# A DLRM tower on eight cores: another PSUM place for the fourth step of the pair interaction, and two unread products ahead of it

## The edit

`x_ps` and `sum_ps` become views of one tensor `side` of two whole banks. The left products of the fourth step (k = 3) are formed in `side` instead of in slot 0 of `left`; all later steps move by one slot, so that step 4 takes slot 0, step 5 slot 1, and so on. Step 3 no longer waits for anyone, step 4 waits for the reader of step 0, step 5 for the copy of step 1, step 6 for step 2, and step 7 for step 4. In front of step 3 TensorE forms two products of the 128 x 128 identity with 512 columns of `w` into a bank of `side`, which nobody reads. The slots of `h1`, `h2` and `y` move along.

```diff
--- before.py
+++ after.py
@@ -99,7 +99,11 @@
     return m, a + 2 * (n % 2)
 
 
+
 NLEFT = 3
+SPARE_STEP = NLEFT
+
+FILLERS = 2
 NFLATS, NTALLS, NLENTS = 4, 8, 2
 
 ACT_PAIRS = 8
@@ -112,7 +116,7 @@
 CAREFUL = 2
 
 LENT = [AT["tall", n] for n in range(0, NTALL - 4, 4)]
-H1_SLOT = (NSTEP - 4) % NLEFT
+H1_SLOT = (NSTEP - 5) % NLEFT
 
 
 def lent_before(k):
@@ -124,12 +128,15 @@
 
 
 def slot(k):
-    return k % NLEFT if k < NSTEP - 1 else (NSTEP - 3) % NLEFT
+    k = k if k < NSTEP - 1 else NSTEP - 3
+    return k % NLEFT if k < SPARE_STEP else (k - 1) % NLEFT
 
 
 def slot_user(k):
 
-    return k - NLEFT if k < NSTEP - 1 else NSTEP - 3
+    if k == NSTEP - 1:
+        return NSTEP - 3
+    return k - NLEFT - 1 if k <= SPARE_STEP + NLEFT else k - NLEFT
 
 
 assert LENT[-1] < NSTEP - 6
@@ -194,8 +201,9 @@
         y_sb = sb("y_sb", [1, ROWS])
 
         left = ps("left", [P, NLEFT, 2, BANK])
-        x_ps = ps("x_ps", [P, K1, P])
-        sum_ps = ps("sum_ps", [P, TB, P])
+        side = ps("side", [P, 2, BANK])
+        x_ps = side[:, 0, :].rearrange("p (q n) -> p q n", n=P)
+        sum_ps = side[:, 1, 0:TB * P].rearrange("p (t n) -> p t n", n=P)
         z_ps = x_ps[:, 0:TB, :]
         h1_ps = left[:, H1_SLOT, :, :].rearrange("p b (q n) -> p (b q) n", q=2)
         h2_ps = left[:, slot(NSTEP - 2), :, 0:ROWS]
@@ -244,6 +252,9 @@
         def tall_right(n):
             _, a = tall_twins(n)
             return x[:, a:a + 2, :, :].rearrange("p a t n -> p (a t n)").unsqueeze(1).broadcast_to([P, 2, BANK])
+
+        def left_at(k):
+            return side[:, :, :] if k == SPARE_STEP else left[:, slot(k), :, :]
 
         def halves(h):
             return slice(h * D, (h + 1) * D)
@@ -326,7 +337,7 @@
                 act.wait_ge(left_done, k + 1)
                 if n >= NLENTS:
                     act.wait_ge(lent_ready, n - NLENTS + 1)
-                nc.scalar.activation(lent[:, n % NLENTS, :].rearrange("p (h c) -> p h c", h=2), left[:, slot(k), :, :],
+                nc.scalar.activation(lent[:, n % NLENTS, :].rearrange("p (h c) -> p h c", h=2), left_at(k),
                                      ACT.Copy).then_inc(lent_copied, 1)
 
             for k in range(NSTEP):
@@ -368,20 +379,20 @@
                 if s[0] == "row":
                     right = fields[:, 2 * s[2]:2 * (s[2] + GROUP), :].rearrange("p f d -> p (f d)")
                     right = right.unsqueeze(1).broadcast_to([P, 2, BANK])
-                    factors, out = left[:, slot(k), :, :], flat_products(k).rearrange("p (h c) -> p h c", h=2)
+                    factors, out = left_at(k), flat_products(k).rearrange("p (h c) -> p h c", h=2)
                 elif s[0] == "square":
                     right = fields[:, 2 * s[2]:2 * (s[2] + 2), :].rearrange("p f d -> p (f d)")
                     right = right.unsqueeze(1).broadcast_to([P, 4, BANK // 2])
-                    factors = left[:, slot(k), :, :].rearrange("p h (m c) -> p (h m) c", m=2)
+                    factors = left_at(k).rearrange("p h (m c) -> p (h m) c", m=2)
                     out = flat_products(k).rearrange("p (h c) -> p h c", h=4)
                 elif s[0] == "next":
                     right = fields.rearrange("p (j f) d -> p j (f d)", f=4)[:, s[1]:s[1] + 4, 2 * D:4 * D]
                     right = right.unsqueeze(1).broadcast_to([P, 2, 4, 2 * D])
-                    factors = left[:, slot(k), :, :].rearrange("p h (m c) -> p h m c", m=4)
+                    factors = left_at(k).rearrange("p h (m c) -> p h m c", m=4)
                     out = flat_products(k).rearrange("p (h m c) -> p h m c", h=2, m=4)
                 else:
                     right = fields.rearrange("p (j f) d -> p j (f d)", f=4)[:, :, D:3 * D].rearrange("p j (h d) -> p h j d", h=2)
-                    factors = left[:, slot(k), :, :].rearrange("p h (j d) -> p h j d", d=D)
+                    factors = left_at(k).rearrange("p h (j d) -> p h j d", d=D)
                     out = flat_products(k).rearrange("p (h j d) -> p h j d", h=2, d=D)
                 nc.vector.tensor_tensor(out, factors, right, ALU.mult).then_inc(prod_ready, 1)
 
@@ -389,7 +400,7 @@
                 _, n = STEPS[k]
                 if n >= NTALLS:
                     dve.wait_ge(tall_summed, (n - NTALLS) // TURN + 1)
-                nc.vector.tensor_tensor(tall_products(n), left[:, slot(k), :, :], tall_right(n), ALU.mult).then_inc(prod_ready, 1)
+                nc.vector.tensor_tensor(tall_products(n), left_at(k), tall_right(n), ALU.mult).then_inc(prod_ready, 1)
 
             def end_sums(k):
                 t, c, at = z_place(k)
@@ -438,7 +449,7 @@
             def left_flat(k):
                 _, c, t = STEPS[k]
                 s = FLAT_CELLS[c]
-                at = left[:, slot(k), :, :]
+                at = left_at(k)
                 if s[0] == "own":
                     pe.wait_ge(w_own_loaded, 16)
                     for j in range(NM // 2):
@@ -463,7 +474,7 @@
                 for u in range(2):
                     col = (2 * (n % 2) + u) * P
                     for h in range(2):
-                        last = nc.tensor.matmul(left[:, slot(k), h, u * ROWS:(u + 1) * ROWS], w[halves(h), i, col:col + P],
+                        last = nc.tensor.matmul(left_at(k)[:, h, u * ROWS:(u + 1) * ROWS], w[halves(h), i, col:col + P],
                                                 x[halves(h), m, :, :].rearrange("p t n -> p (t n)"), start=True, stop=True)
                 last.then_inc(left_done, 1)
 
@@ -505,7 +516,10 @@
             for k in range(NSTEP):
                 if k < CAREFUL and k:
                     pe.wait_ge(prod_ready, dve_before(k))
-                elif k >= NLEFT:
+                if k == SPARE_STEP:
+                    for _ in range(FILLERS):
+                        nc.tensor.matmul(side[:, 0, :], ident[:, :], w[:, 0, :], start=True, stop=True)
+                if k > SPARE_STEP:
                     if slot_user(k) in LENT:
                         pe.wait_ge(lent_copied, lent_before(slot_user(k)) + 1)
                     else:
```

## The program it belongs to

```python
e = jnp.stack([tbl_f[ids[:, f]] for f in range(32)], axis=1)      # (2048, 32, 64), float32
idx_i, idx_j = np.triu_indices(32, k=1)                           # 496 pairs
left = jnp.einsum('bpd,pde->bpe', e[:, idx_i, :], L0_rec_W)       # W is (496, 64, 64)
z = jnp.sum(left * e[:, idx_j, :], axis=-1)
h = jnp.concatenate([z, dense_ctx], axis=1)                       # (2048, 512)
h = jnp.maximum(h @ W_top1 + b_top1, 0.0)                         # 512 x 512
h = jnp.maximum(h @ W_top2 + b_top2, 0.0)                         # 512 x 256
y = h @ W_top3                                                    # 256 x 1
```

## The kernel as it stood

| what | value |
|---|---|
| time, median of 3 runs | 188.94 us (188.23 to 189.11) |
| the profiled execution | 190.19 us; span of its slowest core (core 1) 188.6 us |
| spans of the eight cores | 179.8 to 188.6 us |
| TensorE (PE) busy on core 1 | 108.7 us, 58% of the span, 856 matmul records |
| GpSimd (POOL) busy | 113.0 us, 60%; 60.6 us of it are gathers |
| ScalarE (ACT), VectorE (DVE) busy | 78.7 us (42%), 71.3 us (38%) |
| chain that ended last | PE 46%, POOL 32%, issue 10% |

### Profiler output for the unedited kernel

One profiled execution on the slowest core, in us unless ns is written; L12 is line 12 of the kernel. 1 busy time (PEld: TensorE's weight loads), 2 busy tenths in 40 slices (PEclk: granted clock), 3 DMA queues, 4 the chain that ended last, 5 costly groups with the idle time before them and its releaser, 6 DMA issues.

```text
span 188.6 us, 3052 instructions; the slowest of 8 cores (179.8 to 188.6 us)
## 1 busy us (share of the span) xinstructions
PE 108.7 (58%) x856; PEld 68.8 (36%) x856; DVE 71.3 (38%) x88; ACT 78.7 (42%) x528; POOL 113.0 (60%) x140
## 2 busy tenths in 40 slices
PE   0001111231111111123739999999999999999995
PEld 0000000010000000010525655555676778886682
DVE  0000000000000000000237879898989798978011
ACT  0012110111111111110039598989899989854111
POOL 3777877777778777720209295868686867722000
PEclk9999999999999999999985899999999999999999
DMA  4999999811111111100000000000000000000000
GB/s 97 291 304 315 339 332 304 273 24 28 28 28 28 28 30 27 26 17 0 0 0 3 0 0 7 0 0 2 3 0 3 2 7 0 3 2 0 3 0 0
DMA packets 5506, 12.04 MB, mean 64 GB/s; under 512 B 2161, under 2 KB 2162, under 8 KB 5362
## 3 DMA queue, kind: packets, MB, share of 16 engines
q1 hardware_dynamic: 3442, 9.76, 16.3%
q0 software_dynamic: 2048, 2.10, 5.0%
HBM read 11.85 MB, written 0.00 MB: 63 GB/s over the span
## 4 chain that ended last, share of the span: by engine, by line
PE 46%; POOL 32%; issue 10%; another core or an unknown queue 7%; DMA 2%; ACT 1%; ACTq 0%; POOLq 0%
POOL rows L288 32%; PE left L466 16%; PE left L453 14%; PE sum_ps L480 8%; PE left L499 4%; PE left L446 2%; PE left L544 2%; DMA ids_sb<-ids 1%; DMA rows<-tbl,ids_sb 1%; ACT lent L329 1%; PE left L548 0%; PE x_ps L494 0%; ACT h2T L354 0%; PE left L550 0%
## 5 line engine op out<-in xcount | busy, mean ns | idle before, releaser
L386 DVE TENSOR_TENSOR flat<-left,rows 128x1024 f32<-128x1024 f32 x30 | 36.5, 1217 | 102.5 <-remote 96.4
L288 POOL DMA_INDIRECT rows<-tbl,ids_sb x64 | 60.6, 946 | 19.0 <-issue 17.0
L321 ACT ACTIVATE flat<-flat 128x64 f32<-128x64 f32 x240 | 57.5, 243 | 6.6 <-DVE flat L386 6.6
L428 PE MATMUL x_ps<-ident,rows 128*128 128x128 f32 x32 | 14.3, 446 | 69.6 <-DMA rows<-tbl,ids_sb 53.5
L321 ACT ACTIVATION_READ_ACCUMULATOR flat<-flat 128x1 f32 x240 | 45.2, 188 | 0.0
L466 PE MATMUL left<-x,w 64*128 64x256 f32 x256 | 36.9, 410 | 4.2 <-DVE flat L386 4.2
L297 POOL TENSOR_TENSOR flat<-flat 128x256 f32<-128x256 f32 x30 | 21.9, 729 | 26.9 <-DVE flat L386 26.9
L453 PE MATMUL left<-w,x 64*128 64x512 f32 (+2 forms) x192 | 33.3, 459 | 3.8 <-ACT lent L329 3.1
L314 ACT ACTIVATE x<-x_ps 128x128 f32<-128x128 f32 x32 | 8.9, 278 | 60.9 <-PE x_ps L428 38.1
L428 PEld LDWEIGHTS x_ps<-ident,rows 128*128 128x128 f32 x32 | 5.8, 182 | 77.7 <-issue 77.7
L466 PEld LDWEIGHTS left<-x,w 64*128 64x128 f32 x256 | 25.6, 201 | 19.0 <-issue 17.1
(11 more groups left out here) (28 smaller groups left out, 23.0 us busy)
## 6 DMA issues: line engine op xcount, KB each, us to landing
w<-w_cross SPq DMA_DIRECT2D x15, 512.0 KB, 5.9
rows<-tbl,ids_sb POOLq DMA_INDIRECT x64
w_sb<-w SPq DMA_DIRECT2D x1, 1024.0 KB
w_sb<-w SPq DMA_DIRECT2D x1, 512.0 KB
w_own_sb<-w_own SPq DMA_DIRECT2D x1, 256.0 KB
ids_sb<-ids SPq DMA_DIRECT2D x1, 32.0 KB, 2.3
z<-dense SPq DMA_DIRECT2D x1, 16.0 KB
w_sb<-w SPq DMA_DIRECT2D x1, 1.0 KB
```

Of the source, the lines that this page charges most:

```text
L288: pool.indirect_dma_start(rows[:, t, f, :], None, tables[f], bass.IndirectOffsetOnAxis(ap=ids[:, t, f:f + 1], axis=0),).then_inc(rows_load ...
L321: last = nc.scalar.activation(pair, pair, ACT.Copy, accum_out=z[:, t, c, at + r:at + r + 1])
L386: nc.vector.tensor_tensor(out, factors, right, ALU.mult).then_inc(prod_ready, 1)
L428: nc.tensor.transpose(x_ps[:, i % K1, :], pair, ident[:, :]).then_inc(x_in_psum, 1)
```

## Forecast, written ahead of the run

TensorE was taken as the bound. Core 1 falls 4.0 us to 184.6 us, fillers put core 0 at 185.0 to 186.8 us; the slowest core near 186 us, with the time 0.3 us above, gives 186.3 us, range 184.8 to 190.3 us.

## On the chip

Faster: a run takes 0.79% less time than it did.

The changed kernel takes 187.28 us (median of 6 runs) against 188.82 us for the kernel before; the ratio is 0.9921, with an interval of 0.9893 to 0.995. That is 1.5 us less: faster, and inside the predicted range, but little more than half of the 2.6 us that were forecast. Executions over 1.5% above the fastest one of their kernel are left out of every ratio and count in this document: one of these six, at 202.18 us with two cores at a mean clock of 0.907, and 193.61, 202.19 and 190.19 us among the experiments.

What follows compares the result with a forecast made beforehand.

Steps and rivals of the forecast that it cites:

- The gap behind the fourth step costs the clock: Core 1: after TensorE idles 3.08 us to 98.68 us, clock granted at 0.5; four steps take 6.8 us, later 3.7 us.
- The unread products fill the gap: Core 1, from 95.6 us: 1.8 us of fillers and 1.0 us of the fifth step fill the gap to about 98.6 us.
- The new place saves time by itself: Fifth step waits only for the first's product, so its 1.0 us runs in the gap; the copy wait moves to the sixth.
- The slowest core before, core 1, 4.0 us less: Three full-clock steps end the eighth step near 101.4 us instead of 105.45 us; core 1 from 188.6 to 184.6 us.
- The slowest core near 186 us, and the time 0.3 us above it: Slowest core after the change ends near 186 us; the timed run lay 0.3 us above the span.
- The cost of the unread products, 1.8 us at full clock: Two 512-column products before the fourth step: 0.91 us each at 2.4 GHz, 1.8 us for two, twice that at 1.2 GHz.
- On the undisturbed cores they are bare cost: Cores without such a gap: fillers add 1.8 to 3.6 us on TensorE, core 0 at 185.0 to 186.8 us.
- Something holds TensorE itself until 97.5 us, and the products only queue: Rival: fillers queue behind the late copy's cause, clock falls anyway, time about 191 us; slower was given 0.21.

## Afterwards

### Why the prediction of a gain was right, and why it was too large

The main cause is the clock of TensorE on the two cores whose copy of the second step is late ("late cores"). The kernel before lets TensorE idle there for 2.3 to 3.1 us, and on three of the four such cores in two traces the clock was then granted at 0.5 (1.2 GHz) for several steps. The first sum of tall products then came 6.4 to 7.7 us after the copy's end. On the fourth, where the clock stayed at 2.4 GHz, it came 5.06 us after it, against 4.98 us in the changed kernel. From that sum to the end both take 82.3 to 82.5 us. The loss through the clock, 1.4 to 2.7 us, is what the change takes away, and the measured gain is 1.5 us (ratio 0.9921). The executions without a trace say the same by the mean clock of each core: with the kernel before it fell on 57 of 62 late cores, whose spans were 186.2 to 188.6 us, against 185.0 to 185.7 us on the five where it stayed; with the changed kernel it fell on none of ten, and their spans were 184.8 to 186.1 us.

The forecast of 2.6 us was too large mostly by a term outside the stretch: the distance between the slowest span and the time, put at 0.3 us and measured at 1.6 us.

Behind the late copy in the two traces of the kernel before, the first step took 2.08, 2.08 and 1.42 us on the three cores where the clock fell and 1.13 us on the one where it stayed. The Trainium skill says on the page "TensorE: Matmul & The Clock Gate", section "What's actually happening", that the array is throttled by default and activity releases it; by that rule a wait can bring the throttle back. The traces agree in part: a step took 2.08 us behind gaps of 3.08 and 2.82 us, but 1.13 us behind one of 2.27 us.

- **The gap behind the fourth step costs the clock.** Right, and the core of the gain. But it isn't certain: in traces with only the fourth step's new place (nothing in front of it) the clock was kept after idle gaps of 1.84, 2.82 and 3.17 us and lost after 1.92, 2.23 and 3.26 us. With one or two unread products in front the gap was 1.44 us or less and the clock stayed on all six late cores of three traces; over all executions it still fell on 2 of 20 late cores where the products stood in front without the new place.
- **The unread products fill the gap.** Right: TensorE ran through on core 3 and the clock stayed at 1.000. They weren't needed for the time, however. With the place alone the kernel took 187.35 us (ratio 0.991 to the kernel before on the same chip), and with the unread products alone 187.49 us (0.9926), against 187.28 us (0.9921) with both. The products nearly always keep the clock. The place makes its fall rarer (9 of 38 late cores instead of 57 of 62; why, is open), and cheaper: TensorE finishes the fifth step before the late copy ends, so that VectorE has one product more to work on, and a fall then costs 0.5 to 0.75 us instead of 1.4 to 2.7 us. With both the clock fell on none of the late cores, but the median is no better for it.
- **The new place saves time by itself.** Wrong for the way that was meant: the prediction counted the fifth step, done ahead, as 1.0 us saved. At full clock the kernel with the old slots takes 5.05 us between the copy's end and the first sum, the one with the new place 4.98 us. VectorE is the reason. Once the late copy is released, it begins a product every 1.13 us, while TensorE needs about 1 us a step; a step done ahead only waits for it. What the place does save, it saves through the clock.
- **The slowest core before, core 1, 4.0 us less.** This term was too large. The sum put three steps behind the copy back to back at 0.9 us. In the changed kernel TensorE waits 0.54 us for VectorE at the eighth step, which ends 3.8 us after the copy and not 2.9 us. At the first sum the most that was gained is 7.7 - 5.0 = 2.7 us, and that against the worst core seen; on the other three late cores of before the difference is 1.4, 1.4 and 0.1 us. Core 1 did end at 184.8 us, where 184.6 us were forecast, but by luck: its late copy ended 1.2 us earlier in that execution.
- **The slowest core near 186 us, and the time 0.3 us above it.** The first half came out, at 185.5 to 186.1 us in the five executions that are counted, though late cores set it in four of them, and the forecast had expected the six others ("undisturbed cores") to end last. The second half is the term that was mis-sized and made the forecast gain too large. The 0.3 us set the median of the timed runs, 188.94 us, against the span of another, slower execution (188.6 us, which itself took 190.19 us). Within one execution the time lies 1.5 to 1.6 us above the slowest span, before and after (187.69 against 186.1 us), and 186 and 1.6 us give 187.6 us. For the same reason 188.6 us was too long a start: in 29 other executions of the kernel before the slowest core took 186.8 to 188.5 us, 187.7 us in the median. Between the two profiled executions, 190.19 and 187.69 us, the gain is 2.5 us; between the medians it is 1.5 us.
- **The cost of the unread products, 1.8 us at full clock.** A little low: at a step where TensorE is busy they cost 2.1 us (84.4 to 84.6 us from the first sum to the end instead of 82.3 to 82.5), and the kernel took 189.69 us. At their place they took 2.3 and 3.2 us on the late cores, inside a wait; on core 3 half of their records took 0.59 us, the longest 0.98 us.
- **On the undisturbed cores they are bare cost.** Right in kind: these cores became 1.4 to 3.3 us longer. Core 0 went from 183.2 to 184.6 us, where 185.0 to 186.8 us were forecast; the step behind the unread products took 1.13 us where it had taken 1.95 us, which gave part back. The cost hardly shows in the time, as a late core was the slowest in four of five executions, but the room is used up: in the fifth an undisturbed core was the slowest, at 185.5 us.
- **Something holds TensorE itself until 97.5 us, and the products only queue.** This rival would have given 191 us. It did not happen: the first sum came 5.0 us after the late copy's end, 2.7 us sooner than on the worst core before.

What stays open is why the copy is late on two cores of a die. VectorE stands idle for 6.91, 7.03, 7.63 or 7.64 us after its first product there, in every kernel, whatever TensorE does meanwhile, and ScalarE's copy begins 0.07 us ahead of VectorE. On the other cores that idle is 4.22 us at most. No experiment looked for the cause. The Trainium skill says on the page "Perfetto Trace Analysis", section "Summary: the profiler window per engine type", that TensorE's ends in a profile are estimates; so the true end of its steps isn't seen here, but two unread products more or less didn't move the release.

### What to carry to other kernels

Compare the cores of one execution before looking at averages: the slowest core lost 2.7 us through a clock that fell on two cores only, and cost that lands on faster cores is free as long as they stay faster. Take the time and the span from the same execution, as the distance between them (1.6 us here) is as large as the gain. When a fall of TensorE's clock is the loss, there are two remedies, unread work in the wait or one more step of reserve for the reader behind it; try each alone, as together they may add nothing to the median, even where they make the loss rarer still. Before counting a step done ahead as gain, look at the pace of the engine that reads it.

### What the runs showed of the hardware

- An idle gap of TensorE of the same length may or may not cost the clock: 2.82 us kept it in one trace and lost it in another, and 2.27 us kept it where 2.23 us lost it. The low clock then lasted for 3 to 7 us (0.66 or 0.51 as a mean over 98 to 103 us).
- The late release of two engines at once comes in steps: VectorE's idle after its first product is 6.91 to 7.03 us or 7.63 to 7.64 us on the late cores, on cores 1 and 3 or 5 and 7 by the chip, never on both dies in one trace.
- Two float32 products of 128 x 128 by 512 columns cost 2.1 us on a busy TensorE at the full clock.
- A step can take twice its time where the granted clock reads 1.00. On core 1 in the second trace of the kernel before, the third and the fourth step took 1.94 us each with a granted clock of 1.00 from 92 to 96 us, and the fifth, behind an idle gap of 2.27 us, took 1.13 us.
- How often the clock falls behind such a gap can only be counted over many executions: on 57 of 62 late cores of the kernel before, on 9 of 38 with the new place of the fourth step and nothing in front, on 2 of 20 with two unread products in front and the old slots, on none of 22 with one or two unread products and the new place.
- Within one execution the time lay 1.5 to 1.6 us above the span of the slowest core, in every kernel here.
